# Seven block products instead of eight in the FFN's second product, and all of h built during the output projection

## The edit

Each step of the FFN's second product is now written over 2 x 2 blocks (two halves of 128 hidden features, two blocks of 512 tokens, two halves of the output rows), as seven products of sums and differences of the blocks. Per step there are 7 x 4 = 28 bank results of 3 matmuls (84), in place of 16 of 6 (96). Six accumulators (four output quarters, `g5` and `g6`, four tiles each) take them: one VectorE add for each result, two for the four results of the fourth product (32 adds). The extra accumulators are folded into the output quarters only when a half of the tokens ends. Step 31 is written otherwise: 4 x 5 banks of 6 matmuls (120), with 28 adds.

The operands of the seven products need sums of w2 (four GpSimd operations more for each prepared block in the attention, splits and stores of 1792 columns in place of 1024) and sums of y (VectorE two and GpSimd two a step; seven ScalarE casts and seven GpSimd differences a step, in place of four and four). The accumulators of the next half start from 2(xn) loaded from HBM. Products of y and of w2 lie in rings of ten buffers.

To free VectorE in the FFN, all eight chunks of h are built in the output projection: subtraction, sums and the low part all on VectorE, the affine step on ScalarE, GpSimd no longer taking part. ScalarE does its share between the evacuations of the projection's tiles, after those named in `AT_A` and `AT_T`. The four chunks of the second 1024 tokens are built first, stored, and read back in the middle of the FFN.

```diff
+ZW = [3, 6, 4, 0, 1, 5, 2]
+ZNEED = [3, 3, 4, 4, 6, 6, 7]
+YOP = [3, 1, 0, 2, 5, 4, 6]
+RING = 10
+AT_A = [3, 4, 9, 10, 14, 16, 20, 21]
+AT_T = [5, 7, 11, 12, 17, 18, 22, 24]
...
 # GpSimd, attention
+            def p_sums(k, kind):
+                a = lambda o: pd(k, kind, o, 256)
+                gpsimd.wait_ge(pdq[kind], k + 1)
                 gpsimd.tensor_tensor(a(1024), a(0), a(768), ALU.add)
                 gpsimd.tensor_tensor(a(1536), a(256), a(0), ALU.subtract)
...
             for u in range(NU):
                 if u >= 1:
+                    p_sums(u - 1, 1)
                     p_lo(u - 1)
                 for ci in SPLIT[u]:
                     split_lo(ci)
-                p_sums(u)
+                p_sums(u, 0)
...
 # VectorE, output projection
-            for n in range(4):
-                for j in range(2):
-                    h_2x(n, j)
-                vector.drain()
-                for j in range(2):
-                    h_mul(n, j)
-                h_affine(n)
-                h_xlo(n)
-                h_sums(n)
+            def h_scaled(n):
+                vector.wait_ge(hxl[n % 2], 32 * (n // 2 + 1))
+                vector.wait_ge(hrl, 48 * (n // 4 + 1))
+                for j in range(2):
+                    t = h_rows(n)[j]
+                    inst = vector.tensor_tensor(t, t, stat(0, j), ALU.subtract)
+                inst.then_inc(hsb, 1)
+                vector.drain()
+                for j in range(2):
+                    inst = vector.scalar_tensor_tensor(
+                        hx(n, 2048 + 1024 * j, 1024).rearrange("r (j t) -> r j t", j=2),
+                        h_rows(n)[j], 2.0, stat(1, j), ALU.mult, ALU.mult)
+                vector.drain()
+                vector.tensor_tensor(hx(n, 3072, 512), hx(n, 3072, 512), hx(n, 3584, 512),
+                                     ALU.subtract).then_inc(h2x, 1)
+                for j in range(2):
+                    t = h_rows(n)[j]
+                    inst = vector.tensor_tensor(t, t, stat(2, j), ALU.mult)
+                inst.then_inc(hmu, 1)
+            def h_lows(n):
+                _, t_hi, _, t_lo = h_op(n)
+                vector.wait_ge(hhi, n + 1)
+                vector.tensor_tensor(t_lo, hx(n, 2048, 2048), t_hi, ALU.subtract).then_inc(hlo, 1)
...
+            for n in range(0, 8, 2):
+                h_scaled(n)
+                h_scaled(n + 1)
+                h_split(n)
+                h_lows(n)
+                h_split(n + 1)
+                h_lows(n + 1)
...
 # ScalarE, output projection
             for i in range(1, 32):
                 wo_out(i)
                 s_keep(i - 1)
-                if i in (9, 13, 19, 24):
-                    h_x((9, 13, 19, 24).index(i))
-                if i in (11, 15, 21, 26):
-                    h_t((11, 15, 21, 26).index(i))
+                if i in AT_A:
+                    h_affine(AT_A.index(i))
+                    h_x(AT_A.index(i))
+                if i in AT_T:
+                    h_t(AT_T.index(i))
...
 # SyncE, the queue of the output projection
+            for n in range(8):
+                if n + 1 < 8:
+                    keep_2x(n + 1)
+                if n == 2:
+                    sync.wait_ge(hsb, 4)
+                    load_stats(0, 0)
+                    load_stats(0, 1)
+                    sync.wait_ge(hmu, 4)
+                    load_stats(0, 2)
+                if n < 4:
+                    keep_h(n)
+                if n + 2 < 8:
+                    load_h(n + 2)
...
 # VectorE, FFN
+                    if g >= 1:
+                        for v in (2 * r, 2 * r + 1):
+                            z_add(g - 1, v)
+                            if g in (NSUB, NST - 1) and v >= 20:
+                                folds(g - 1, v)
+                    if r == 12:
+                        y_comb(g, 0)
+                        y_comb(g, 1)
+            for nt in range(4):
+                for i in range(7):
+                    z_add_last(nt, i)
...
 # ScalarE, FFN
+                if g == NSUB:
+                    g_four(0)
+                    g_four(1)
+                    g_five()
...
 # TensorE, FFN
+            def z_mm(s, v):
+                j, nt = divmod(v, 4)
+                if v == 0:
+                    tensor.wait_ge(w2l[s % 2], 112 * (s // 2 + 1))
+                if nt == 0:
+                    tensor.wait_ge(yop, 7 * s + ZNEED[j])
+                sb, vb = divmod(28 * s + v - 5, 28)
+                if sb >= 0:
+                    jb, nb = divmod(vb, 4)
+                    tensor.wait_ge(zev, 32 * sb + read_at(jb, nb, 1) + 1)
+                z_part(s, j, nt, zbank(s, v), True, True).then_inc(zd, 1)
...
             for g in range(NST):
                 for r in range(14):
                     y_half(g, r)
-                    if 1 <= g < NST - 1:
-                        for k in z_after(r):
-                            z_mm(g - 1, k)
...
+                    if g >= 1:
+                        z_mm(g - 1, 2 * r)
+                        z_mm(g - 1, 2 * r + 1)
+            for nt in range(4):
+                z_last(nt)
```

More of the change, by code:

```diff
@@ L144 @@
 NST = 2 * NSUB
-HSTEP = {1: 4, 4: 5, 7: 6, 10: 7}
 def turn_bank(b, j):
@@ L155, in fin_step, with c_tile, ring, on_dve @@
     return [2 * (g - 18), 2 * (g - 18) + 1] if 18 <= g < 26 else []
[L158 to L166, removed]
+def c_tile(t, nt):
+    return 4 * (t // 2) + nt, t % 2
+def ring(i):
+    return i % RING
+def on_dve(e):
+    return e % 4 != 1 or e >= 12
+def g_muls(e):
+    return sum(on_dve(i) for i in range(e + 1))
+AT_A = [3, 4, 9, 10, 14, 16, 20, 21]
+AT_T = [5, 7, 11, 12, 17, 18, 22, 24]
 def build_nc():
@@ L391, in build_nc @@
         h2x = sem("h2x")
-        h2s = sem("h2s")
+        h2s = [sem("h2s%d" % i) for i in range(2)]
         hmu = sem("hmu")
@@ L509, in _, with load_stats @@
             keep_prep(NPAIR - 1)
-            def load_h(n):
[L513 to L519, removed]
-                    for j in range(3):
[L521 to L525, removed]
+            def load_stats(H, j):
+                sync.dma_start(
+                    out=rw(XR_O + 1024 * j, 1024),
+                    in_=st_sc[j:j + 1, 1024 * H:1024 * H + 1024]
+                    .partition_broadcast(P)).then_inc(hrl, 16)
+            def load_h(n):
+                H, k = 1 - n // 4, n % 4
+                if n == 0:
+                    for kind in range(2):
+                        sync.wait_ge(plo[kind], NPAIR)
+                    sync.wait_ge(dd, NU)
+                    sync.wait_ge(st2, 16)
+                    for j in range(3):
+                        load_stats(1, j)
                     sync.wait_ge(kd, NU)
@@ L584, in load_2x @@
[L584 to L593, removed]
+                    for j in range(2):
+                        sync.wait_ge(h2s[j], 16 * 4)
@@ L595, in load_fp, with load_w2 @@
+                    load_w1(n - 6)
+            def load_w2(s, j):
+                i = 2 * (s % NSUB)
+                m = 512 * ZW[j]
+                sync.dma_start(out=w2_slot(s, j).rearrange("r (h w) -> r h w", h=2),
+                               in_=w2_sc[i:i + 2, :, m:m + 512].rearrange("h r w -> r h w")
+                               ).then_inc(w2l[s % 2], 16)
             def load_fp(f):
-                nt, blk = z_tile(f)
+                n, blk = c_tile(GT[f // 4], f % 4)
+                if f == 0:
+                    for j in range(4):
+                        sync.wait_ge(gst[j], 16 * 4)
@@ L619, in _ @@
             sync.wait_ge(wod, 32)
-            load_w2(0)
-            load_w2(1)
-            for g in range(NST):
[L623 to L635, removed]
+            for t in (3, 1, 0, 2):
+                for nt in range(4):
+                    n, blk = c_tile(t, nt)
+                    o = 512 * (2 * blk + n // 4)
+                    sync.dma_start(out=g5(nt) if t == 3 else zt(n, blk),
+                                   in_=r_sc[0, n % 4][:, o:o + 512]).then_inc(zxl[t], 16)
+                if t == 3:
+                    for j in range(7):
+                        load_w2(0, j)
+            for j in range(3):
+                load_w2(1, j)
+            for j in range(4):
+                sync.wait_ge(sst[j], 16 * 8)
+            for g in range(NST):
+                if g >= 1:
+                    for j in range(3, 7):
+                        sync.wait_ge(zd, 28 * (g - 1) + 4 * (j - 3) + 4)
+                        load_w2(g, j)
                 for f in fin_step(g):
@@ new lines, in _ @@
+                y_lo(g, 1)
+                y_lo(g, 2)
+                y_comb(g, 0)
+                y_lo(g, 3)
+                y_lo(g, 4)
+                y_lo(g, 5)
+            y_comb(NST - 1, 1)
+            y_lo(NST - 1, 6)
+            for e in list(range(12)) + [12, 14]:
+                z = zt(*c_tile(LT_[e % 4], e // 4))
+                if e % 4 == 1 and e < 12:
+                    gpsimd.wait_ge(gsi, e + 1)
```

(89 more changed lines are left out.)

540 lines of the change are left out of this document (271 added, 269 removed).

## The computation

```python
def layernorm(x, eps=1e-5): ...
def phi(x): return softplus(x) + 1e-6

xn = layernorm(x)                                   # x: 8 x 2048 x 1024
# linear attention, 16 heads of 64, a running state per head
q, k, v = xn @ Wq.T, xn @ Wk.T, xn @ Wv.T
kv_t = kv_(t-1) + phi(k_t) v_t^T ;  z_t = z_(t-1) + phi(k_t)
s = (phi(q_t) kv_t / (phi(q_t) . z_t + 1e-6)) @ Wo.T
# FFN on the same xn
h = layernorm(xn) * gamma + beta
w1 = (fc1_q - 128) * fc1_scales                     # 1024 x 4096, groups of 128 rows
w2 = (fc2_q - 128) * fc2_scales                     # 4096 x 1024
y = silu(h @ w1 + b1)
f = xn + 0.5 * (y @ w2 + b2)
out = x + s * silu(f)
```

## The kernel as it stood

| | before |
|---|---|
| time, median of 3 | 2158.93 us (2158.54 to 2481.22) |
| profiled execution, its own time | 2159.46 us |
| span of the profiled core | 2157.9 us (cores: 2143.5 to 2157.9) |
| TensorE busy | 2106.3 us, 98% |
| VectorE busy | 1059.9 us, 49% |
| GpSimd busy | 652.1 us, 30% |
| ScalarE busy | 534.5 us, 25% |
| DMA | 324.30 MB, mean 150 GB/s |
| chain that ended last | 91% TensorE, 4% DMA |

### One profiled run, no edit

The page is one execution under the profiler, slowest core; times in us unless marked ns, Lnnn a source line. Parts: engine busy times, 40 slices in busy tenths (PEclk is TensorE's granted clock), DMA queues, the critical chain, the costliest instruction groups (busy, mean ns, idle before and its releaser), DMA issues.

```text
span 2157.9 us, 32854 instructions; the slowest of 8 cores (2143.5 to 2157.9 us)
## 1 busy us (share of the span) xinstructions
PE 2106.3 (98%) x11489; PEld 1126.8 (52%) x11489; DVE 1059.9 (49%) x1689; ACT 534.5 (25%) x773; POOL 652.1 (30%) x426
## 2 busy tenths in 40 slices
PE   6999999999999899999999999999999999999998
PEld 4676776776676444444444444444444444444443
DVE  6745555555455428145454646444443454444435
ACT  4333334334334212211111211211111112111112
POOL 1145536446347434021221222211122232221113
PEclk9999999999999899999999999999999999999999
DMA  7259778778779974432334142325323334322153
GB/s 210 72 160 246 204 180 226 203 175 232 191 208 225 251 216 156 157 112 99 118 123 141 66 174 88 132 84 174 124 83 125 124 113 151 118 97 93 54 181 127
DMA packets 99841, 324.30 MB, mean 150 GB/s; under 512 B 9520, under 2 KB 16992, under 8 KB 98656
## 3 DMA queue, kind: packets, MB, share of 16 engines
q1 hardware_dynamic: 91040, 299.13, 46.7%
q10 hardware_dynamic: 8640, 23.07, 3.2%
HBM read 236.15 MB, written 86.01 MB: 149 GB/s over the span
## 4 chain that ended last, share of the span: by engine, by line
PE 91%; DMA 4%; DVE 1%; issue 1%; POOL 1%; ACT 1%; DVEq 1%; SPq 0%; POOLq 0%; ACTq 0%
PE PS L1412 21%; PE PS L1413 21%; PE PS L1414 21%; PE PS L1418 20%; DMA RW<-fs 2%; PE PS L1528 2%; PE PS L1483 1%; PE PS L1524 1%; PE PS L1505 1%; DMA w_sc<-RH 1%; DMA RW<-wo 1%; PE PS L1491 1%; PE PS L1593 1%; POOL RH L705 1%; PE PS L1540 1%
## 5 line engine op out<-in xcount | busy, mean ns | idle before, releaser
L744 POOL TENSOR_TENSOR RW<-RW 128x512 bf16<-128x512 f32 x128 | 156.5, 1224 | 865.1 <-ACT RW L1384 865.1
L1077 DVE TENSOR_TENSOR RX<-PS,RX 128x512 f32<-128x512 f32 x352 | 241.9, 690 | 354.1 <-PE PS L1414 352.2
L1412 PE MATMUL PS<-RW,RX 128*128 128x512 bf16 x1024 | 388.1, 379 | 0.0
L1413 PE MATMUL PS<-RW,RX 128*128 128x512 bf16 x1024 | 388.1, 379 | 0.0
L1414 PE MATMUL PS<-RW,RX 128*128 128x512 bf16 x1024 | 388.1, 379 | 0.0
L1418 PE MATMUL PS<-RX,RW 128*128 128x512 bf16 x1536 | 350.7, 382 | 0.0
L1412 PE MATMUL PS<-RH,RW 128*128 128x512 bf16 x896 | 339.6, 379 | 1.0 <-ACT RH L1244 1.0
L1413 PE MATMUL PS<-RH,RW 128*128 128x512 bf16 x896 | 339.6, 379 | 0.0
L1414 PE MATMUL PS<-RH,RW 128*128 128x512 bf16 x896 | 339.6, 379 | 0.0
L1378 ACT ACTIVATE RW<-RW,b1s 128x512 f32<-128x512 f32 x128 | 92.4, 722 | 937.0 <-DVE RW L1097 937.0
L1097 DVE TENSOR_TENSOR RW<-PS,RW 128x512 f32<-128x512 f32 x224 | 154.8, 691 | 176.5 <-PE PS L1414 170.7
(11 more groups left out here) (130 smaller groups left out, 2354.4 us busy)
## 6 DMA issues: line engine op xcount, KB each, us to landing
RW<-w_sc SPq DMA_DIRECT2D x32, 1792.0 KB, 10.9
RX<-w_sc SPq DMA_DIRECT2D x32, 1024.0 KB, 6.4
RW<-fq SPq DMA_DIRECT2D x47, 512.0 KB, 11.1
RW<-fs SPq DMA_DIRECT2D x47, 512.0 KB, 13.2
w_sc<-RH SPq DMA_DIRECT2D x20, 896.0 KB, 5.7
w_sc<-RW SPq DMA_DIRECT2D x12, 896.0 KB, 6.2
w_sc<-RH SPq DMA_DIRECT2D x20, 512.0 KB, 5.1
RH<-fq SPq DMA_DIRECT2D x17, 512.0 KB, 7.6
```

Of the source, the lines that this page charges most:

```text
L744: gpsimd.tensor_tensor(WB[:, y + 512:y + 1024], rw(YT_O + 512 * q, 512), WB[:, y:y + 512], ALU.subtract).then_inc(yop, 1)
L1077: vector.tensor_tensor(z, src, z, ALU.add).then_inc(zev, 1)
L1412: tensor.matmul(out, lh, rh_, start=start, stop=False)
L1413: tensor.matmul(out, lh, rl, start=False, stop=False)
```

## Forecast, written ahead of the run

TensorE was taken to bound the kernel: 2159 - 75 + 48 (projection) + 16 (half ends) + 5 (y operand) + 3 (tail) + 5 (attention) = 2161 us, stated as 2153 because the waits were rather full; range 2112 to 2190.

## Timing with the edit

Change in run time: +7.3%.

| | before | after |
|---|---|---|
| time, median | 2158.7 us | 2314.0 us (2306.3 to 2333.5) |
| ratio to before | | 1.073 (95%: 1.065 to 1.082), slower |
| span of the profiled core | 2157.9 us | 2312.5 us |
| TensorE busy | 2106.3 us, 98% | 2067.2 us, 89% |
| VectorE busy | 1059.9 us | 1422.3 us |

In some executions, of either kernel, the cores of one die or of both ran at a lower granted clock and took well over 100 us longer; no comparison here rests on those.

A forecast was written before the change was run, and what follows sets the result against it.

The forecast's parts named there:

- 75 us off TensorE's path: FFN: 348 fewer matmuls at 0.2155 us each shorten TensorE's work by 75 us.
- given back in the output projection: Output projection: VectorE building h alone makes TensorE's projection end near 960 instead of about 911 us, 48 us lost.
- at the ends of a token half: FFN, both half ends: folds on VectorE, and reloads at the first, stop TensorE some 10 and 6 us.
- 3 for the tail: End of the kernel: the tail grows by 3 us.
- 5 for the attention: Attention: GpSimd's four sums per unit and their contention with VectorE cost 5 us.
- 5 for an operand of y: FFN: the third y operand's chain, about 3.9 us, is tight against 18 matmuls, 3.9 us; 5 us in all.
- Its named way to a slower kernel: Attention: sums of w2 delay each of 32 units by over 1.5 us, about 2205 us; slower by over 2%: 0.17.
- the building of h in eight chunks: Output projection: VectorE work of 120 us, about 150 with casts and loads, from 791 to near 945 us; TensorE's projection waits.
- the steady steps: FFN, normal step: 168 matmuls take 36.2 us; VectorE's 28 us of operations follow the pace.

## Looking back

### Why the prediction was wrong

It said 2153 us (2112 to 2190), no change: 75 us off TensorE's path, given back in the output projection (48 us) and at the ends of a token half (16 us). The time was 2314 us, 7.3% slower.

**Main cause.** The change fills VectorE, GpSimd and the queue of SyncE so that pieces of work which had slack before now stand, in program order, in front of what TensorE needs. TensorE's new waits are the loss, not its work, and most of them are a matter of order. Four edits of order alone, which leave out no arithmetic and no byte, bring 2314 us back to 2178 us, 136 of the 155 us lost: the finish of the first token half asked for at the start of a step (64 us alone), the loads of x ahead of stores (34 us), later places of ScalarE's work in the projection (18 us), and the reload of one accumulator ahead of eight activations (17 us). Each is the time with that edit against 2314.0 us; the last three are single executions, and the changed kernel's own executions spread from 2306 to 2333 us.

**The account.** Against the kernel before, in the traces: 75 us of matmuls saved; projection 80 us longer; waits in the steps that finish the first token half 56; waits at the ends of a half 36, other waits 1; tail 6.5; attention 23; and 27 us of the FFN that are neither matmul at full clock, nor wait, nor tail. That makes 155. The prediction had 75 saved against 48 for the projection, nothing for the finish, 16 for the ends, 3 for the tail, 5 for the attention, nothing for the clock and 5 for an operand of y: 2161 us by its sum, 2153 as stated. Its named way to a slower kernel, sums of w2 that delay every attention unit by over 1.5 us (48 in all), was not what happened: the whole attention grew by 23.

**The saving was right.** 348 matmuls at 0.2155 us are 75 us; the trace has 5760 weight loads in the FFN before and 5412 after. In steps that neither finish nor reload anything TensorE does not wait: 400 us hold 1851 weight loads, a step takes 36.2 us and not 38.8. The 5 us that I had put down for the third of the seven operands made from y, whose chain of evacuation, difference, cast and low part I reckoned to be as long as its slack, did not appear: TensorE has no wait between 1046 and 1600 us.

**The step that failed: the finish of the first half was not in the sum.** In steps 18 to 25 of the FFN GpSimd has to multiply, add and hand over two output tiles between two low parts of y. That was so before, but SyncE then asked for the first tile's data ahead of the step's first low part (at 1587 us for a low part at 1597 us, in one step); the change puts the step's four loads of w2 in front, each behind a wait for a product of this step. In step 18 the first data are asked for at half of the step, the second after the first tile is stored, and GpSimd stands in front of both: eight waits of TensorE, 5 to 11 us each, 56 us in all. With only the loads and stores of these tiles moved ahead in SyncE's order, the same work and the same bytes, all waits on GpSimd went from 67.4 to 12.9 us, those of these eight steps from 56 to 2, and the FFN became 72 us shorter. I had read the diff of the loads and the diff of GpSimd's order, and not laid one beside the other.

**The projection was mis-sized, 48 us against 80.** That the building of h in eight chunks, now a chain on VectorE alone, bounds the stage was right: 116 us of work (I had said 120), and with ScalarE's places moved later the projection was only 12 us shorter while its waits stayed above 50 us. But the chain took 174 us and not 150, and began at 814 and not at 791 us. (Two slips of a few microseconds in the working, 791 + 150 taken as 945 and the old end of the projection as 911 in place of 907.5, nearly cancel.) 41 of its 174 us are waits for x: the loads stand in SyncE's queue behind stores that wait for later results. With the loads first, these waits were 11 us and the projection 27 us shorter. The later start comes from the attention: the load of the first x stands behind the stores of the last prepared weights, and with the four GpSimd sums for each block of w2 left out the chain began at 800 us. Of the 80 us, 65 are TensorE's waits for the evacuations; the granted clock was 0.84 over the stage against 0.98 before, and 0.50 for some microseconds behind each long wait.

**The ends of a token half were sized at 16 us and made waits of 36.** Behind the folds (the additions of the extra accumulators to the output quarters, in front of the sums of y on VectorE) TensorE stood still for 6.2 us in step 16 and 10.2 us in step 31. At the start of step 17 it stood still for another 19.5 us, since ScalarE issued the reload of the fifth accumulator behind eight activations and their stores; issued ahead of them, VectorE's wait for it went from 23.9 to 10.6 us and TensorE's at this place from 19.5 to 5.0.

**The attention was sized at 5 us and took 23.** With the four GpSimd sums for each block of w2 left out, the attention ends 11 us earlier in the median of the cores (766.9 to 755.8 us; 745.0 in the kernel before). Beside the sums VectorE's dequantization, with its operands in SBUF, takes longer: 3757 ns an operation for the blocks in one of its buffers, 3115 without the sums, 2327 in the kernel before. The rest, wider casts and stores, is not shown by a run.

**The price of the clock was not in the sum.** At the waits of 5 us and more the granted clock was 1.00 as TensorE stopped, fell to 0.50 in the wait and was still 0.50 for some microseconds after it. The wait of 6.2 us in step 16, from its start to after its end (stretch, length, busy and matmuls, clock, DMA share, GB/s):

```profile
1612.00:1616.00 4.00, 0.00 (x0) 1.00 1.01 371
1616.00:1618.00 2.00, 0.00 (x0) 0.51 0.69 284
1618.00:1622.00 4.00, 3.98 (x10) 0.50 0.02 6
1622.00:1624.00 2.00, 2.00 (x9) 0.79 0.51 104
```

In 4 us 10 matmuls started in place of 18 or 19: about 2 us lost behind this wait. Behind the waits of 19.5 and 10.2 us the same 0.50 stood for the first 2 to 4 us. Over the FFN, 1302.1 us less 5412 x 0.2155 = 1166.3 of matmuls, 93.3 of waits inside it and 13.6 of tail leaves 29 us for eleven such places, and the same reckoning of the kernel before leaves 2. That all of the 29 is half clock is not shown. The Trainium skill, "TensorE: Matmul & The Clock Gate", in "What's actually happening", says that "the default state is throttled, and activity releases the throttle"; by that rule every long wait costs more than its length, and the trace agrees: 0.50 behind the wait, 1.00 again after matmuls had run. The tail, 13.6 against 7.1 us behind the last matmul, was 6.5 us longer where I had said 3: seven additions and up to four multiplications for each four tiles are left to VectorE at the end.

**What is left of the idea.** With the four edits the kernel is at 2178 us, still 1% above before. The FFN then gains 36 us of its 75; the projection costs 36 us, since 116 us of VectorE work, casts and loads start only when the attention is over, and this part is VectorE's load and not order; the attention costs 19 us. So even well ordered, the change as it stands moves the bound out of the FFN rather than removing it. Whether h can be built earlier, or w2's sums elsewhere, was not tried.

### What to carry to other kernels

When a change adds work to engines beside the critical one, add up not only their busy time but, for each in-order queue, what now stands in front of the operations that the critical engine waits for; do this in the rarely run steps (ends of a half, finishing, reloads) as well as in the steady one, for here the steady steps were right to the microsecond and the exceptions cost over 90 us. In a queue of transfers put the loads that somebody waits for ahead of stores, and never behind a wait for a result that comes later. A wait of TensorE of some microseconds costs its length and, in these traces, 2 to 3 us more around it, in which the granted clock was 0.50 for some microseconds.

### What the runs showed of the hardware

Some of VectorE's operations with both tensor inputs in SBUF took half the time once GpSimd was idle: the multiplication of 1024 columns of x took 2850 ns in the projection before, where GpSimd worked on other chunks, and 1218 ns after. Three of the four pairs of these operations before the change began 0.2 us behind a GpSimd operation of 4.07 us and took 6.05 us, where a pair after the change took 2.35. The subtraction over 1536 columns, also with both inputs in SBUF but with no GpSimd operation in front of it in either kernel, took 1758 and 1750 ns; the operations that read one input from PSUM stayed at 684 to 691 ns in both kernels, beside a GpSimd busy 20 to 32% of the FFN. First before, then after:

```profile
L952 DVE TENSOR_TENSOR RW<-RW 128x1024 f32<-128x1024 f32 x8 | 22.5, 2850 | 0.4
```

```profile
L1044 DVE TENSOR_TENSOR RW<-RW 128x1024 f32<-128x1024 f32 x16 | 18.8, 1218 | 0.0
```

The Trainium skill, "SBUF — State Buffer", in "SBUF: two separate sides", says that a VectorE instruction with two SBUF inputs contends with a GpSimd instruction that reads SBUF and that the one which comes second waits for the whole of the other; the multiplication agrees: the 6.05 us of a pair are about what is left of GpSimd's 4.07 us and then the pair's own 2.35. This is a likely reason why taking GpSimd out of the building of h cost less VectorE time than the count of operations says: eight chunks took 116 us of VectorE's time against 70 us for four before, although each chunk now has more operations there.
